# Layer-1 mixing: squared norms of the keys from a Gram matrix of the weights, summed on VectorE

### What is the reference?

```python
q = (einsum('bsd,dhk->bshk', inputs, Wq) + bq) * KD ** -0.25     # k the same way, v without the scale
def _phi(x, proj):
    u = einsum('bshd,md->bshm', x, proj)
    sq = 0.5 * sum(square(x), axis=-1, keepdims=True)
    return exp(u - sq) * (1.0 / sqrt(M)) + EPS_ATT
phi_q, phi_k = _phi(q, proj), _phi(k, proj)
kv = einsum('bshm,bshk->bhmk', phi_k, v)
z = einsum('bshm,bhm->bsh', phi_q, phi_k.sum(axis=1))
attn = einsum('bshm,bhmk->bshk', phi_q, kv) / z[..., None]
attn_out = einsum('bshk,hkd->bsd', attn, Wo) + bo
```

### What was edited?

For keys, M's first 256 columns no longer hold the weights but the upper triangle of their Gram matrix, diagonal blocks as they are and the block above the diagonal doubled. Columns 0 to 127 of the second row block are zero by construction, so the second of the two products of a key slot covers 384 columns. VectorE multiplies the result by the row and sums it (`norms`) into the bias of the exponential, in place of ScalarE's square, sum and negation. The queries stay as they were. The sums of the keys come three slots late instead of two, and two constants of the head's end move by one slot.

```diff
@@ -2064,14 +2064,14 @@
         raw_loaded = {m: sem("loaded_" + m) for m in "qkvo"}
         w_turned, wt_ready, prod_ready, m_ready, vo_ready = (
             sem(x) for x in ("w_turned", "wt_ready", "prod_ready", "m_ready", "vo_ready"))
-        zu_ready, phi_ready, phi_used = sem("zu_ready"), sem("phi_ready"), sem("phi_used")
+        zu_ready, nb_ready, phi_ready, phi_used = sem("zu_ready"), sem("nb_ready"), sem("phi_ready"), sem("phi_used")
         a_zeroed, at_ready, ko_ready, ko_kept = (sem(x) for x in ("a_zeroed", "at_ready", "ko_ready", "ko_kept"))
         pqt_ready, o_ready, up_free = sem("pqt_ready"), sem("o_ready"), sem("up_free")
         edges = Edges1(k, s)
 
-        SUMS, TURN, OUT, ADD = 2, 3, 6, 7
+        SUMS, TURN, OUT, ADD = 3, 3, 6, 7
         Q_TURN, Q_PROD, K_TURN, K_PROD, V_TURN, V_PROD = 5, 8, 11, 14, 17, 20
-        A_KEEP, KO_MADE, KO_KEPT = T + 1, T + 3, T + 4
+        A_KEEP, KO_MADE, KO_KEPT = T + 2, T + 4, T + 4
 
 
         def preps(m, h):
@@ -2082,6 +2082,10 @@
 
         def is_key(g):
             return 0 <= g < TILES and g % HEAD < T
+
+        def key(g):
+
+            return g // HEAD * T + g % HEAD
 
         def query(g):
 
@@ -2155,8 +2159,12 @@
                                              start=(kc == 0), stop=(kc == KC - 1))
                     for c in range(KC):
                         for kc in range(KC):
-                            ins = nc.tensor.transpose(UP[:, 1, c * KD + kc * 128:c * KD + kc * 128 + 128],
-                                                      WT[:, kc, c * 128:c * 128 + 128], k.IDENT[:])
+                            if m == "k":
+                                ins = nc.tensor.matmul(UP[:, 1, c * KD:(c + 1) * KD - c * 128], WT[:, kc, c * 128:c * 128 + 128],
+                                                       WT[:, kc, c * 128:D], start=(kc == 0), stop=(kc == KC - 1))
+                            else:
+                                ins = nc.tensor.transpose(UP[:, 1, c * KD + kc * 128:c * KD + kc * 128 + 128],
+                                                          WT[:, kc, c * 128:c * 128 + 128], k.IDENT[:])
                     ins.then_inc(prod_ready, 1)
 
                 def values_out(h):
@@ -2178,8 +2186,9 @@
                         pe.wait_ge(phi_ready, g - 2)
                     n = g % T
                     for c in range(KC):
-                        ins = nc.tensor.matmul(ZU[0:P, g % 3, :], XNT[:, c, n * P:n * P + P], M[g // T % 3][:, c, :],
-                                               start=(c == 0), stop=(c == KC - 1))
+                        lo = c * 128 if is_key(g) else 0
+                        ins = nc.tensor.matmul(ZU[0:P, g % 3, lo:512], XNT[:, c, n * P:n * P + P], M[g // T % 3][:, c, lo:512],
+                                               start=(c == 0), stop=(c == KC - 1), skip_group_check=True)
                     ins.then_inc(zu_ready, 1)
 
                 def key_sums(g):
@@ -2271,8 +2280,14 @@
                 def keep_products(m, h, j):
                     act.wait_ge(prod_ready, preps(m, h))
                     nc.scalar.activation(M[j % 3][:, :, KD:512], UP[:, 0, :].rearrange("p (c m) -> p c m", c=KC), ACT.Copy)
-                    nc.scalar.activation(M[j % 3][:, :, 0:KD], UP[:, 1, :].rearrange("p (c m) -> p c m", c=KC), ACT.Copy
-                                         ).then_inc(m_ready, 1)
+                    if m == "k":
+                        nc.scalar.activation(M[j % 3][:, 0, 128:KD], UP[:, 1, 128:KD], ACT.Copy, scale=2.0)
+                        for c in range(KC):
+                            ins = nc.scalar.activation(M[j % 3][:, c, c * 128:c * 128 + 128], UP[:, 1, c * KD:c * KD + 128],
+                                                       ACT.Copy)
+                    else:
+                        ins = nc.scalar.activation(M[j % 3][:, :, 0:KD], UP[:, 1, :].rearrange("p (c m) -> p c m", c=KC), ACT.Copy)
+                    ins.then_inc(m_ready, 1)
 
                 def keep_values(h):
                     act.wait_ge(prod_ready, preps("v", h))
@@ -2281,15 +2296,19 @@
 
                 def features(g):
 
-                    act.wait_ge(zu_ready, g + 1)
+                    b = g % 4
+                    if is_key(g):
+                        act.wait_ge(nb_ready, key(g) + 1)
+                    else:
+                        act.wait_ge(zu_ready, g + 1)
                     if g >= 4:
                         act.wait_ge(phi_used, g - 3)
-                    b = g % 4
-                    nc.scalar.activation(squares[:], ZU[0:P, g % 3, 0:KD], ACT.Square, scale=QSCALE * 0.5 ** 0.5,
-                                         accum_out=sq[:, b:b + 1])
-                    act.drain()
-                    nc.scalar.activation(nb[:, b:b + 1], sq[:, b:b + 1], ACT.Copy, scale=-1.0)
-                    act.drain()
+                    if not is_key(g):
+                        nc.scalar.activation(squares[:], ZU[0:P, g % 3, 0:KD], ACT.Square, scale=QSCALE * 0.5 ** 0.5,
+                                             accum_out=sq[:, b:b + 1])
+                        act.drain()
+                        nc.scalar.activation(nb[:, b:b + 1], sq[:, b:b + 1], ACT.Copy, scale=-1.0)
+                        act.drain()
                     nc.scalar.activation(PHI[b][:], ZU[0:P, g % 3, KD:512], ACT.Exp, bias=nb[:, b:b + 1]).then_inc(phi_ready, 1)
 
                 def keep_turned(g, q):
@@ -2351,6 +2370,14 @@
                     v.tensor_copy(WT[:, :, UNIT], bias[:, "qkv".index(m), h, :])
                     v.drain().then_inc(wt_ready, 1)
 
+                def norms(g):
+
+                    v.wait_ge(zu_ready, g + 1)
+                    if g >= 4:
+                        v.wait_ge(phi_ready, g - 3)
+                    v.tensor_tensor_reduce(ZU[0:P, g % 3, 0:KD], ZU[0:P, g % 3, 0:KD], XN[:, g % T, :], -0.5 * QSCALE ** 2, 0.0,
+                                           ALU.mult, ALU.add, nb[:, g % 4:g % 4 + 1]).then_inc(nb_ready, 1)
+
                 def add(q):
                     h, n = q // T, q % T
                     z = rz[:, q % 2:q % 2 + 1]
@@ -2381,6 +2408,8 @@
                 turned_weights("k", 0)
                 for g in range(TILES + ADD):
                     h, i = g // HEAD, g % HEAD
+                    if is_key(g):
+                        norms(g)
                     if query(g - ADD) is not None:
                         add(query(g - ADD))
                     if g < TILES:
```

### Where does the old version spend its time?

How to read it: one execution, slowest core, us unless ns; L and a number is a source line. 1 busy time by engine, 2 the same in 40 slices (tenths; PEclk the granted TensorE clock), 3 DMA queues, 4 the chain that set the end, 5 groups by cost and what they waited for, 6 DMA issues and landing times. The chain is left out here.

```text
span 3226.6 us, 38296 instructions
## 1 busy us (share of the span) xinstructions
PE 2558.4 (79%) x10245; PEld 1543.1 (48%) x10245; DVE 1924.6 (60%) x4336; ACT 1095.5 (34%) x3040; POOL 1587.7 (49%) x1707
## 2 busy tenths in 40 slices
PE   0854557887469776999999999999996886856993
PEld 0321223333247533665656565665655675533662
DVE  3459997886577411586776768677776886110001
ACT  0310001443023132545454545445451465422220
POOL 0235664777420013677776777777744442023333
PEclk8975666888679988999999999999996899877997
DMA  2224554666300035566665666566553000105653
GB/s 92 77 83 160 175 179 137 205 196 211 97 22 1 5 124 153 173 210 197 203 221 176 224 204 212 186 219 214 187 174 107 1 1 16 53 26 162 204 176 122
DMA packets 213810, 450.35 MB, mean 140 GB/s; under 512 B 47581, under 2 KB 131513, under 8 KB 209032
## 3 DMA queue, kind: packets, MB, share of 16 engines
q0 software_dynamic: 94720, 276.02, 27.9%
q1 hardware_dynamic: 114748, 168.13, 15.2%
q10 hardware_dynamic: 4160, 4.10, 0.4%
HBM read 304.71 MB, written 143.32 MB: 139 GB/s over the span
## 5 line engine op out<-in xcount | busy, mean ns | idle before, releaser
L2181 PE MATMUL ZU<-M,XNT 128*125 128x512 f32 x1600 | 750.4, 592 | 1.2 <-ACT M L2274 1.2
L398 POOL DMA_INDIRECT G<-support,SRC x416 | 408.4, 982 | 245.1 <-issue 111.6
L2181 PEld LDWEIGHTS ZU<-M,XNT 128*125 128x125 f32 x1600 | 294.6, 187 | 220.1 <-issue 198.7
L1919 POOL DMA_INDIRECT kv<-keys_and_values,SRC x272 | 267.5, 983 | 106.4 <-issue 81.0
L2288 ACT ACTIVATE squares<-ZU 125x256 f32<-125x256 f32 x400 | 153.4, 383 | 487.0 <-PE ZU L2181 486.9
L1912 POOL DMA_INDIRECT X<-queries,DST x208 | 204.0, 981 | 121.3 <-issue 57.9
L1912 POOL DMA_INDIRECT q<-queries,DST x208 | 201.2, 967 | 75.0 <-issue 61.5
L421 DVE SCALAR_TENSOR_TENSOR G<-G,SAME 128x256 f32<-128x256 f32 x416 | 201.7, 485 | 54.8 <-DMA G<-support,SRC 19.9
L668 PE MATMUL PS<-PHIBUF,QKV 125*32 125x512 f32 x400 | 87.8, 967 | 163.4 <-DVEq L370 163.4
L2224 PE MATMUL UP<-KO,PQT 128*125 128x257 f32 x800 | 207.6, 381 | 5.9 <-DVE ACC L2364 5.1
L2192 PE MATMUL AP<-PHI,XN 125*128 125x256 f32 x800 | 205.7, 379 | 0.0
(11 more groups left out here) (430 smaller groups left out, 5157.9 us busy)
## 6 DMA issues: line engine op xcount, KB each, us to landing
running_sums<-G SPq DMA_DIRECT2D x104, 512.0 KB, 3.2
running_sums<-kv SPq DMA_DIRECT2D x34, 1088.0 KB
running_sums<-X SPq DMA_DIRECT2D x18, 1088.0 KB, 6.7
G<-support,SRC POOLq DMA_INDIRECT x416
keys_and_values<-OUT SPq DMA_DIRECT2D x25, 253.9 KB
kv<-keys_and_values,SRC POOLq DMA_INDIRECT x272, 5.0
rows_by_expert<-zeros SPq DMA_DIRECT2D x8, 500.0 KB
XR<-rows_by_expert SPq DMA_DIRECT2D x8, 500.0 KB
```

The costliest lines, as they stand in the source:

```text
L398: self.nc.gpsimd.indirect_dma_start(out=self.G[:, t, :], out_offset=None, in_=self.table, in_offset=bass.IndirectOffsetOnAxis(ap=self.k.SR ...
L1919: gather(out=self.KV[n % 3][:, t, :], out_offset=None, in_=k.keyval, in_offset=bass.IndirectOffsetOnAxis(ap=k.SRC[:, edge:edge + 1], axis= ...
L2181: ins = nc.tensor.matmul(ZU[0:P, g % 3, :], XNT[:, c, n * P:n * P + P], M[g // T % 3][:, c, :], start=(c == 0), stop=(c == KC - 1))
```

### What were the times without the change?

| | before |
|---|---|
| median of 3 runs | 3225.25 us (3222.16 to 3235.22) |
| the profiled execution's own time | 3228.38 us |
| its span in the trace | 3226.6 us |
| granted TensorE clock, mean of the span | 0.875 |
| busy in the span: PE, PEld | 2558.4 us (79%), 1543.1 us (48%) |
| busy in the span: DVE, ACT, POOL | 1924.6 us (60%), 1095.5 us (34%), 1587.7 us (49%) |

### What was expected?

TensorE was taken as the bound, busy 1147 of 1153 us. Its 43 us less 6 us gave 37 us (3188 us); VectorE would eat about two thirds, leaving near 12 us: 3213 us, range 3186 to 3250.

### Faster or slower?

Faster: a run takes 0.89% less time than it did.

| | before | after |
|---|---|---|
| median | 3227.16 us (4 runs, 3222.16 to 3235.22) | 3198.33 us (4 runs, 3195.02 to 3201.69) |
| ratio to before, 95% interval | | 0.9911 [0.9898, 0.9924] |
| profiled execution's own time, span | 3228.38, 3226.6 us | 3201.69, 3199.8 us |
| busy in the span: PE, DVE, ACT | 2558.4, 1924.6, 1095.5 us | 2523.2, 1996.5, 960.4 us |

The change made the program 28.8 us faster. The stage is compared here from its first key product to its last output product. First the kernel before: the fourth head's key half, its query half and the whole stage, in the columns of the earlier trace rows.

The account below looks back on a forecast made before the run.

Parts of the forecast that it names:

- TensorE's shorter product: Key slots: two of four 512-column instructions go down to 384 columns, 0.22 us a slot, 43 us over 200 slots.
- Gram products: Each of eight heads: 1536 instruction columns, about 1.3 us, replace four transposes of 0.60 us; 6 us more.
- how much of this VectorE takes back: Key halves: VectorE holds up TensorE in parts, eating about two thirds of the 37 us; near 12 us stay.
- the 100 us that was put on them: VectorE in key slots: a norm put at 0.5 us, from a 484 ns PSUM pass; 100 us in all.
- VectorE's waits for ScalarE's exponentials: Each of 52 steps waits 3.6 us so far; part of that now stands ahead of the next norm.
- the three product buffers: Key slots: three ZU buffers hide only some 4 us of lateness; pieces up to 3 us sit between norms.
- The rival, 3245 us: Key halves run at VectorE's pace, about 3 us a slot; about 3245 us; slower by over 0.5% given 0.24.

### Why was the prediction right in direction and too small?

- **Main cause, foreseen: TensorE's shorter product.** In a key slot the second of two products covers 384 columns instead of 512. The forecast put 0.22 us on that and 43 us on 200 slots. With that shortening alone, and everything else as before, the program was 43.3 us faster (ratio 0.9870) and the stage of the change 42.8 us shorter; with everything but the shortening it was 10.2 us slower. A column price read from the distance of the slots, 0.43 us for 512 columns of one instruction, was exact. The Trainium skill (FP8 and Floating Point Precision, section TensorE Precision Notes) says that true 32-bit products take four passes through the array, and VectorE: DVE Perf Modes (section on the TRN2 errata) gives a matrix multiplication 6 cycles and one for each column; by an estimate from both pages a 512-column product takes 4 x 518 / 2.4 GHz = 0.86 us. The trace agrees: two instructions 0.43 us apart, 0.86 us in all.
- **Gram products: nearly right.** Forecast 6 us more than the transposes that they replace, with 1.3 us a head against the 0.60 us of the transposes' row. They hold TensorE for 1.30 us against 0.44 us of the transposes (the row counts the last one to its end), 0.86 us a head, 6.9 us for eight, of which seven (6.0 us) lie between the first key product and the end of the stage.
- **The step that failed: how much of this VectorE takes back.** From the 43 us less 6 us the forecast kept 37 us as TensorE's own gain and expected VectorE, now in the chain of every key slot, to hold TensorE up for about two thirds of it, 25 us, so that near 12 us stay. It held TensorE up for about 7 us: the stage became 29.7 us shorter, and 42.8 less 6.0 is 36.8. The program became 28.8 us faster. The measured 3198 us lies inside the stated range of 3186 to 3250 us, but near its lower end: the gain is more than twice the one forecast.
- **Why it was so much less.** First, the norms cost less engine time than the 100 us that was put on them: VectorE's busy time rose by 71.5 us, because the read of the sum (141 ns) and the next instruction overlap with the 434 ns pass. By an estimate, a straight line between one norm a slot (71.5 us more work, 7 us lost) and two (138 us, 31.5 us lost), 100 us would have cost some 18 us, so this explains rather more than half of the step from 25 to 7 us. The Trainium skill (VectorE: DVE Perf Modes, section on the TRN2 errata) prices a pass over 256 elements from PSUM to SBUF at 120 + 256 cycles of 0.96 GHz, 0.39 us by estimate. The trace lies above it: 424 ns for a pass that writes to SBUF (in the run with every norm done twice) and 434 ns for the norm itself, which writes back to PSUM. Second, the forecast counted VectorE's waits for ScalarE's exponentials, 3.6 us a step, as a load on key slots. They gave way: 187 us before, 82 us after, and in the key halves alone 115 us before, 19 us after. In their place VectorE stood 74 us ahead of norms, mostly for products that were not there yet. ScalarE's list also became 136 us lighter, and no run separates its share in this. VectorE was busy 52.3 of 76.1 us of a key half, and 58.5 of 71.8 us afterwards. Third, the three product buffers took up the lateness: a norm began 4.16 us after its product at worst, its exponential was done at least 1.2 us before TensorE began to overwrite that product, and no product ever waited for an exponential.
- **Where the loss was as large as feared, and larger.** With every norm done twice, VectorE's busy time rose by another 66 us and the stage by 24.4 us: 31.5 of the 36.8 us were then gone, and TensorE did wait for exponentials (11 times, 6.0 us). The forecast's picture was of a VectorE close to its limit; its loss of 25 us lies between one norm a slot and two.
- **What the 7 us are.** They are output products of the previous head that run in the first slots of a key half and wait for VectorE's additions to free their buffers. Counted from start to start they came 7.1 us late in sum, in slots 2 to 4 of the key halves; before, and with the shorter product alone, none was late. 42.8 less 6.0 less 7.1 is the 29.7 us of the stage. With the addition put ahead of the norm they came 3.5 us late and the stage was 3.7 us shorter, in one profile. Why the rest of them are late is not shown.
- **The rival, 3245 us,** had key halves run at VectorE's pace, 3 us a key slot. They ran at TensorE's: slots started 2.37 us apart and TensorE was busy 71.4 of 71.8 us of a key half. Its 25 slots held 58.5 us of VectorE work, 2.3 us a slot, with the slots of weight preparation on top.

### What carries over to other kernels?

When work moves from an idle engine onto a busier one to shorten the bound engine's part, price the shortening by the distance of the bound engine's repeats and take it nearly whole, unless the receiving engine's busy time in that very stretch, with overlaps taken off, comes near the stretch's new length. Here 58.5 of 71.8 us cost a fifth of the gain, and 64.7 of 73.2 us nearly nine tenths of it. Waits of the receiving engine for a partner that runs in step with the bound engine can be room and not load, as they were here: see whether they would shrink. Then look at what else the receiving engine releases; here it was the additions that free output buffers, half of the remainder by being queued behind the new work.

### Unexpected in the hardware

- A pass of VectorE with a sum is two instructions, and the pair overlaps with its neighbours: 434 and 141 ns in the rows, but 71.5 us of added busy time for 200 pairs, 0.36 us each. Where a second pass followed at once, the read of the sum took 83 ns in the median:

```profile
L2379 DVE CUSTOM_DVE_ANT_0 masked<-ZU,XN x200: 410/424/426, 1272.8 to 2348.7; 125x256 f32<-125x256 f32 x100
L2379 DVE DVE_READ_ACCUMULATOR2_ANT nb<- x200: 76/83/85, 1273.2 to 2349.0; 125x1 f32 x100
```

- In this stage VectorE's delay of TensorE grew out of proportion: the first 71.5 us of extra work cost 7 us, the next 66 us cost 24.
